# A state-space phase with work moved from VectorE to ScalarE: first convolution tap, layer-norm scaling, expert rows, D times x

## Chip, cores and metric

One core of a Trainium2 chip. The metric is the device time of one launch in microseconds (us), the median of three runs.

## What is computed

An input x of 16 sequences, 128 tokens and 256 features goes through six residual layers, each behind a layer norm (without weights): a Mamba-2 state-space block with its mixture of experts, a WKV cross layer, a switch layer, gated linear attention, an attention over channels, and a gated feed-forward layer with a Hadamard transform. Only the state-space block is touched. Cut to what matters:

```python
h = rmsnorm(x, norm_mamba_w)                 # x: the layer norm's output, 16 x 128 x 256
z, xBC, dt = split(h @ in_proj_w.T)          # 512, 512 + 2 * 64, 8 features
xBC = silu(conv1d(xBC, conv_w, 4 taps, causal) + conv_b)
xs, B, C = split(xBC)
dt = softplus(dt + dt_bias); A = -exp(A_log)
# per head (8) and sequence: state = state * exp(dt * A) + dt * x * B ; y = state @ C
y = scan(...) + D * xs
y = rmsnorm(y * silu(z), ssm_norm_w)
h = y @ out_proj_w.T + x
x_moe = moe(rmsnorm(h, norm_moe_w))          # 8 experts, top 2
```

## The kernel before

The program is six phases one after the other. The first, `mamba_phase`, works on 4 groups of 4 sequences (512 tokens). The scan is written as matrix products within each sequence: a decay matrix of exp(sums of dt * A) for 8 heads, times C B^T masked to the past, times dt x.

Each engine has its own instruction stream in program order, and semaphores tie the streams. A group's work has two parts. `ahead(i, b, s, before)` prepares group i: layer norm, rms norm, transposes, in-projection, dt, convolution, gates. `behind(i, ...)` does the rest for group i, one sequence j after the other. A behind stage is made of 7 slots s. In slot s each engine does the pieces of sequence s, s-1, s-2 and s-3 (`stage_a` to `stage_d`), and among them slot s of `ahead(i + 1)`. So group i+1 is prepared while group i is finished; the opening, `ahead(0)`, runs alone, and behind stage 3 prepares nothing.

VectorE in `ahead`: slot 0 scales four sequences to u_tok (L546); slot 1 and 2 the softplus of dt (L553 to L579), some 25 small steps; slot 3 the taps of convolution tiles 0 and 1 (tile 0 holds B and C, tiles 1 to 4 the 512 features of xs); slot 4 silu of 0 and 1, taps of 2, gate 0; slot 5 gate 1, silu 2, taps of 3; slot 6 taps of 4, gate 2, silu 3 and 4, gate 3. The taps of a tile are one tensor_scalar (L588) and three multiply-adds (L594) of 128x512, into one of two convolution buffers.

VectorE in `behind`: stage_a masks C B^T (gm, L657) and makes xdt (L659); stage_b multiplies the decay (L667); stage_c adds D times x to y, 128 channels at a time (four L674), and multiplies by the gate (L678); stage_d is the scalar steps of the two rms norms and hm (L684, L689, L694), and `stage_d4`, last in the slot, scales the rows for the experts (L701).

ScalarE in `behind`: the exp of the decay (L473), squares (L477, L481), slot 0 the store of the previous group's expert features (L505). In `ahead`: slot 0 the four h_tok (L453), slot 1 h_feat (L458), then pads (L440), tanh of the convolution (L431) and of the gates (L446).

TensorE in slot 0 of `behind`: C B^T of sequence 0, then, once all silu tiles are there, the transposes of xs (L346), bank_d (the sums of dt * A, L353), and the transposes of the previous group's expert rows (L414). In slot 1 after sequence 1's own: the transposes of h_tok (L317), the dt products (L323), in-projection 0 (L304). Then the products for y (L362) and the out-projection (L373, L376) with the other in-projections between them. In-projections 7 and 8 wait for gates 0 and 1, which free their PSUM bank.

GpSimd makes steps_da (L253, 128x1024) for each bank_d, takes the powers -0.5 and adds hm to X. SyncE loads at the start and stores each group's expert rows (L225), once xm_ready says that all four are there. A `link` is a VectorE instruction that signals a semaphore on which VectorE itself then waits, before it reads the result.

Of the kernel before, what the change touches and what calls it, by code (L numbers as in the profile page):

```python
# [25 lines left out]
P = 128  # L26
# [62 lines left out]
def mamba_phase(nc, g):  # L89
# [3 lines left out]
    VEC_START, VEC_AHEAD, VEC_BEHIND = 21, 30, GROUP  # L93
    with ExitStack() as ctx:
# [3 lines left out]
        def ps(name, *shape):  # L98
# [33 lines left out]
        conv = sb("conv", P, 2, GROUP, P)  # L132
# [29 lines left out]
            sem("m_pad_ready"), sem("m_conv_ready"), sem("m_ctanh_ready"), sem("m_feat_ready"))  # L162
        ztanh_ready, gate_ready = sem("m_ztanh_ready"), sem("m_gate_ready")
# [255 lines left out]
        def _(act):  # L419
# [9 lines left out]
            def conv_tanh(i, n):  # L429
                act.wait_ge(conv_ready, i * NCONV + (n + 1))  # L430
                a.activation(tanh[:, n % 2, :], conv[:, n % 2, :, :].rearrange("p a b -> p (a b)"), ACT.Tanh)\  # L431
                    .then_inc(ctanh_ready, 1)
# [9 lines left out]

            def gate_tanh(i, c):
# [4 lines left out]
            def ahead(i, b, s, before):  # L448
                if s == 0:
                    act.wait_ge(rstd_ready, 4 if before else 2)  # L450
                    for j in range(GROUP):
                        act.wait_ge(u_ready, i * GROUP + (j + 1))
# [6 lines left out]
                for kind, n in {1: ((pad, 0), (softplus_exp, 0)),  # L459
                                2: ((pad, 1), (pad, 2)),  # L460
                                3: ((pad, 3), (pad, 4), (conv_tanh, 0), (conv_tanh, 1)),
                                4: ((gate_tanh, 0), (gate_tanh, 1), (conv_tanh, 2)),
                                5: ((gate_tanh, 2), (conv_tanh, 3)),
                                6: ((gate_tanh, 3), (conv_tanh, 4))}.get(s, ()):
                    kind(i, n)

            def behind(i, b, opening, more):
                if opening:
                    act.wait_ge(loaded, LOADS)
# [9 lines left out]
                def stage_d(j):  # L479
                    act.wait_ge(hm_ready, i * GROUP + (j + 1))  # L480
                    a.activation(hm_sq[:], hm[:, j % 2, :], ACT.Square, accum_out=sc[:, j % 2, 2:3]).then_inc(hms_ready, 1)  # L481
                for s in range(SLOTS):
# [6 lines left out]
                    if s == 5 and not opening:  # L489
                        keep_logits(i - 1)  # L490
                    if more:
                        ahead(i + 1, 1 - b, s, 1)
                if not more:
# [16 lines left out]
        def _(dve):  # L510
# [24 lines left out]
            def norm_squares(lo, hi, rstds):  # L535

                dve.wait_ge(rstd_ready, rstds)
                q = slice(lo, hi)
                link(v.tensor_tensor(ms_a[:, q], mean_var[:, q, 1], ln_rstd[:, q], ALU.mult))
                link(v.tensor_tensor(ms_b[:, q], ms_a[:, q], ln_rstd[:, q], ALU.mult))  # L540
                v.tensor_scalar(rms_var[:, q], ms_b[:, q], RMS_EPS, None, ALU.add).then_inc(var_ready, 1)

            def norm_apply(i, b):
                for j in range(GROUP):
                    seq = bass.ds(i * GROUP + j, 1)
                    v.tensor_scalar(u_tok[b][:, j, :], g.X[:, i * GROUP + j, :],  # L546
                                    mean_var[:, seq, 0:1].rearrange("p a b -> p (a b)"), ln_rstd[:, seq],
# [1695 lines left out]
```

## Time and profile before

| what | value |
|---|---|
| median of three runs | 1341.74 us |
| lowest, highest | 1339.62, 1352.96 us |
| the profiled execution, its span | 1340.09 us, 1338.3 us |
| mean granted TensorE clock | 0.897 of full |
| busy in the span: PE, DVE, ACT, POOL | 1112.0, 713.6, 296.3, 293.3 us |
| state-space phase | 0 to about 298 us |
| behind stages 0, 1, 2, 3 begin (xs transposes, L346) | 52.75, 114.52, 181.19, 244.92 us |

The profile names the engines PE (TensorE; PEld is its weight loads), DVE (VectorE), ACT (ScalarE), POOL (GpSimd) and SP (SyncE). A row of the timeline gives start, duration, engine, line, operation, what it writes and reads, count, and in brackets how long the engine had been idle before it and what ended that. Several instructions of one line in a row are merged into one row. Where a buffer of a pair lies in memory that later holds expert weights, its name is moe_w: the odd groups' xs_feat and gate, and one u_tok, show as moe_w.

### The profile page before, as it was taken

To read this page: it belongs to the slowest core of one execution; us is meant where nothing else is said; L and a number is where in the kernel's file an instruction comes from. 1 tells how busy PE (TensorE), PEld (TensorE's weight loads), DVE (VectorE), ACT (ScalarE), POOL (GpSimd) and SP (SyncE) were. 2 spreads that over 40 slices of the span, in tenths; PEclk is the share of its full clock that TensorE was granted. 3 is DMA by queue.
4 is the path that set the end of the run, shared out by engine and by line. 5 is a ranking of instruction groups with operands and counts; after the bars stand their busy time and mean duration, and the time that the engine had idled before them with its cause. 6 is when DMAs were issued, how large, how long until landed. Compare 5 with 4: busy or idle time off the path is not lost. (4 is left out here: it accounts for less than half of the span.)

```text
span 1338.3 us, 16375 instructions
## 1 busy us (share of the span) xinstructions
PE 1112.0 (83%) x5548; PEld 832.2 (62%) x5549; DVE 713.6 (53%) x1516; ACT 296.3 (22%) x601; POOL 293.3 (22%) x332
## 2 busy tenths in 40 slices
PE   4697978773999999994178999579898987799998
PEld 2354545452999999993045655377868675455665
DVE  5785868545222222222887634495866748644322
ACT  2323232210222222220033312203030303211010
POOL 3122232221111111112544200550523320000000
PEclk9887989775999999997579989778898978899999
DMA  6000000005545545453111000300000002100000
GB/s 209 0 1 16 0 16 0 16 27 222 189 165 191 180 173 196 168 185 122 47 48 41 6 1 0 136 1 1 0 0 0 0 0 95 32 1 16 16 16 16
DMA packets 30586, 85.32 MB, mean 64 GB/s; under 512 B 5329, under 2 KB 18642, under 8 KB 23762
## 3 DMA queue, kind: packets, MB, share of 16 engines
q1 hardware_dynamic: 27090, 75.37, 15.9%
q0 software_dynamic: 3456, 9.44, 2.1%
q8 instruction: 22, 0.36, 0.1%
q14 instruction: 18, 0.15, 0.0%
HBM read 75.49 MB, written 9.31 MB: 63 GB/s over the span
## 5 line engine op out<-in xcount | busy, mean ns | idle before, releaser
L979 PEld LDWEIGHTS e_bank_u<-e_x_feat,e_w 128*128 128x128 f32 x1248 | 148.3, 195 | 4.3 <-issue 1.3
L979 PE MATMUL e_bank_u<-e_x_feat,e_w 128*128 128x128 f32 x1248 | 148.8, 279 | 1.8 <-ACT e_x_feat L1003 1.8
L990 PE MATMUL e_bank_o<-moe_w,e_h_feat 128*128 x624 | 141.3, 380 | 0.6 <-DVE e_y_tok L1082 0.6
L990 PEld LDWEIGHTS e_bank_o<-moe_w,e_h_feat 128*128 128x128 f32 x624 | 115.8, 191 | 14.9 <-issue 1.0
L1074 DVE SCALAR_TENSOR_TENSOR e_h_feat<-e_tanh,e_bank_u 128x512 f32<-128x512 f32 x78 | 53.6, 687 | 129.6 <-ACT e_tanh L1011 129.6
L1011 ACT ACTIVATE e_tanh<-e_bank_u 128x512 f32<-128x512 f32 x78 | 46.6, 597 | 214.6 <-PE e_bank_u L979 214.6
L941 POOL DMA_INDIRECT e_x_tok<-xm_rows,e_slot_token x40 | 37.9, 947 | 243.2 <-PE e_bank_x L968 235.5
L1580 POOL TENSOR_TENSOR g_qbd<-g_q_feat,g_head 128x1024 f32<-128x1024 f32 x32 | 72.9, 2283 | 57.5 <-DVE g_q_feat L1770 37.3
L304 PE MATMUL bank_a<-h_feat,win 128*128 128x512 f32 x144 | 74.8, 666 | 10.9 <-DVE gate L612 8.6
L1638 PEld LDWEIGHTS g_bank_y<-g_v_tok,g_att 128*128 128x128 f32 x512 | 66.5, 209 | 2.9 <-issue 2.9
L1082 DVE COPY e_y_tok<-e_bank_o 128x256 f32<-128x256 f32 x39 | 16.5, 424 | 95.5 <-PE e_bank_o L990 95.5
L1638 PE MATMUL g_bank_y<-g_v_tok,g_att 128*128 128x16 f32 x512 | 65.3, 271 | 0.0
L1225 PE MATMUL s_bank_out<-s_w,s_hid 128*128 128x256 f32 x256 | 63.4, 404 | 0.0
L2074 PE MATMUL f_bank_g<-f_n_feat,moe_w 128*128 128x512 f32 x128 | 61.9, 607 | 1.2 <-ACT f_n_feat L2094 1.2
L1215 PE MATMUL s_bank_up<-moe_w,s_w 128*128 (+1 forms) x128 | 58.1, 611 | 3.6 <-ACT s_hid L1278 3.6
L2074 PE MATMUL f_bank_u<-f_n_feat,moe_w 128*128 128x512 f32 x128 | 60.2, 592 | 0.0
L304 PEld LDWEIGHTS bank_a<-h_feat,win 128*128 128x128 f32 x144 | 30.3, 217 | 46.1 <-issue 32.4
L1225 PEld LDWEIGHTS s_bank_out<-s_w,s_hid 128*128 128x128 f32 x256 | 50.1, 201 | 12.4 <-issue 5.6
L1629 PE MATMUL g_bank_s<-g_qbd,g_kt 128*128 128x128 f32 x256 | 39.5, 318 | 20.9 <-DVE g_kt L1782 20.0
L2118 DVE SCALAR_TENSOR_TENSOR f_silu<-f_tanh,f_bank_g 128x512 f32<-128x512 f32 x32 | 22.0, 687 | 63.8 <-ACT f_tanh L2099 63.8
L2084 PE MATMUL f_bank_o<-moe_w,f_hid 128*128 128x256 f32 x256 | 55.9, 379 | 0.0
L1782 DVE TENSOR_TENSOR g_kt<-g_k_feat,g_hop 128x1024 f32<-128x1024 f32 x32 | 53.6, 1676 | 0.1
(367 smaller groups left out, 1881.2 us busy)
## 6 DMA issues: line engine op xcount, KB each, us to landing
e_w<-in_moe_w SPq DMA_DIRECT2D x39, 1024.0 KB, 4.9
moe_w<-in_moe_w SPq DMA_DIRECT2D x8, 1024.0 KB, 8.9
slot_out<-e_y_tok SPq DMA_DIRECT2D x39, 128.0 KB, 1.9
moe_w<-in_ffn_w SPq DMA_DIRECT2D x3, 1024.0 KB, 9.3
xm_rows<-xm_tok SPq DMA_DIRECT2D x4, 512.0 KB, 2.9
k_v_feat<-in_ctx_feat SPq DMA_DIRECT2D x4, 512.0 KB, 4.3
s_w<-in_switch_w SPq DMA_DIRECT2D x2, 1024.0 KB
c_c_tok<-in_ctx SPq DMA_DIRECT2D x4, 512.0 KB, 4.0
```

The source lines that it names most:

```text
L304: last = nc.tensor.matmul(bank_a[(n + 1) % 2][:], win[:, k, start:start + P], h_feat[:, k, :], start=(k == 0), stop=(k == KD - 1))
L979: last = nc.tensor.matmul(bank_u[b][n][:, f, :], w1[b][:, k, P * (HALF * n + f):P * (HALF * n + f + 1)], x_feat[:, b, k, :], start=(k == 0 ...
L990: last = nc.tensor.matmul(bank_o[1 - b][:], h_feat[:, 1 - b, f, :], w2[:, bass.ds(e, 1), f, :].rearrange("p a d -> p (a d)"), start=(f == ...
L1011: nc.scalar.activation(tanh[:, b, n, :], bank_u[b][n][:].rearrange("p f t -> p (f t)"), ACT.Tanh, scale=0.5).then_inc(tanh_ready, 1)
L1074: v.scalar_tensor_tensor(out=h_feat[:, b, HALF * n:HALF * (n + 1), :].rearrange("p f t -> p (f t)"), in0=tanh[:, b, n, :], scalar=1.0, in1 ...
L1215: last = nc.tensor.matmul(bank_up[f % 2][:], w1[:, k, P * f:P * f + P], g.xm_feat[:, k, bass.ds(i * GT, GT)], start=(k == 0), stop=(k == K ...
L1225: last = nc.tensor.matmul(bank_out[j % 2][:], hid[:, f, P * j:P * j + P], w2[:, f, :], start=False, stop=(f == KF - 1))
L1580: p.tensor_tensor(qbd[:, u % 2], bc(q_feat[:, k, tok].rearrange("p (n t) -> p n t", n=NBLK).unsqueeze(2), [P, NBLK, GH, BLK]), bc(head[:]. ...
L1638: last = nc.tensor.matmul(bank_y[j // 2][:, j % 2, col:col + HK], att[:, u % 2, h].rearrange("p n t -> p (n t)"), v_tok[:, j, col:col + HK ...
L1782: v.tensor_tensor(kt[:, u % 2].rearrange("p i (j t) -> p i j t", t=BLK), bc(k_feat[:, k, P * j:P * j + P].rearrange("p (j t) -> p j t", t= ...
L2074: last = nc.tensor.matmul(bank[f % 2][:], w[:, k, P * f:P * f + P], n_feat[:, k, :], start=(k == 0), stop=(k == KD - 1))
L2084: last = nc.tensor.matmul(bank_o[j % 2][:], hid[:, f, P * j:P * j + P], w2h[:, f, :], start=(f == 0), stop=(f == KF - 1))
```

## The change

On ScalarE instead of VectorE: the first tap of each tile (`first_tap`), the layer-norm scaling of u_tok (as scale times x plus bias, the bias being minus mean times rstd, a new small VectorE step `ln_bias`), the scaling of the expert rows (`stage_d4`). D times x is made by ScalarE for a whole group into a new buffer xsd (`skip`, four of 128x512 a group, two at the end of slot 6 of `ahead`, two in slot 0 of `behind`), and stage_c adds it in one VectorE instruction of 128x512. Four convolution buffers instead of two. On ScalarE the scaling of u_tok stands in slot 0 after those two skip products and ahead of the h_tok, and waits for both powers (rstd_ready) as the h_tok do.

```diff
@@ -90,7 +90,8 @@
     NPROJ = NCONV + CI
-    VEC_START, VEC_AHEAD, VEC_BEHIND = 21, 30, GROUP
+    CONVS = 4
+    VEC_START, VEC_AHEAD, VEC_BEHIND = 23, 26, GROUP
     with ExitStack() as ctx:
@@ -129,7 +130,9 @@
         xpad = sb("xpad", P, CI + 1, GROUP, PAD + P)
-        conv = sb("conv", P, 2, GROUP, P)
+        conv = sb("conv", P, CONVS, GROUP, P)
+        xsd = [sb(f"xsd{b}", P, CI, GT) for b in range(2)]
+        ln_bias = sb("ln_bias", P, SEQS)
         tanh = sb("tanh", P, 2, GT)
@@ -160,6 +163,7 @@
             sem("m_pad_ready"), sem("m_conv_ready"), sem("m_ctanh_ready"), sem("m_feat_ready"))
+        tap_ready, xsd_ready = sem("m_tap_ready"), sem("m_xsd_ready")
         ztanh_ready, gate_ready = sem("m_ztanh_ready"), sem("m_gate_ready")
@@ -428,7 +432,7 @@
                 act.wait_ge(conv_ready, i * NCONV + (n + 1))
-                a.activation(tanh[:, n % 2, :], conv[:, n % 2, :, :].rearrange("p a b -> p (a b)"), ACT.Tanh)\
+                a.activation(tanh[:, n % 2, :], conv[:, n % CONVS, :, :].rearrange("p a b -> p (a b)"), ACT.Tanh)\
                     .then_inc(ctanh_ready, 1)
@@ -440,6 +444,18 @@
 
+            def first_tap(i, n):
+                act.wait_ge(proj_used_a, i * NCONV + (n + 1))
+                if n >= CONVS:
+                    act.wait_ge(feat_ready, i * (2 + CI) + (2 if n == CONVS else n - CONVS + 2))
+                m = n - 1 if n else CI
+                a.activation(conv[:, n % CONVS], xpad[:, m, :, 0:P], ACT.Identity, scale=conv_w[:, m, 0:1],
+                             bias=conv_b[:, m:m + 1]).then_inc(tap_ready, 1)
+
+            def skip(i, b, c):
+                act.wait_ge(feat_ready, i * (2 + CI) + (c + 3))
+                a.activation(xsd[b][:, c, :], xs_feat[b][:, c, :], ACT.Copy, scale=d_skip[:, c:c + 1]).then_inc(xsd_ready, 1)
+
             def gate_tanh(i, c):
@@ -448,6 +464,10 @@
                     act.wait_ge(rstd_ready, 4 if before else 2)
+                    for j in range(GROUP):
+                        seq = bass.ds(i * GROUP + j, 1)
+                        a.activation(u_tok[b][:, j, :], g.X[:, i * GROUP + j, :], ACT.Identity, scale=ln_rstd[:, seq],
+                                     bias=ln_bias[:, seq]).then_inc(u_ready, 1)
                     for j in range(GROUP):
@@ -457,16 +477,19 @@
                 for kind, n in {1: ((pad, 0), (softplus_exp, 0)),
-                                2: ((pad, 1), (pad, 2)),
-                                3: ((pad, 3), (pad, 4), (conv_tanh, 0), (conv_tanh, 1)),
+                                2: ((pad, 1), (first_tap, 0), (pad, 2), (first_tap, 1)),
+                                3: ((pad, 3), (first_tap, 2), (pad, 4), (first_tap, 3), (conv_tanh, 0), (conv_tanh, 1)),
                                 4: ((gate_tanh, 0), (gate_tanh, 1), (conv_tanh, 2)),
-                                5: ((gate_tanh, 2), (conv_tanh, 3)),
+                                5: ((gate_tanh, 2), (first_tap, 4), (conv_tanh, 3)),
                                 6: ((gate_tanh, 3), (conv_tanh, 4))}.get(s, ()):
                     kind(i, n)
+                if s == 6:
+                    if not before:
+                        act.wait_ge(loaded, LOADS)
+                    skip(i, b, 0)
+                    skip(i, b, 1)
 
             def behind(i, b, opening, more):
-                if opening:
-                    act.wait_ge(loaded, LOADS)
 
@@ -479,6 +502,12 @@
                     a.activation(hm_sq[:], hm[:, j % 2, :], ACT.Square, accum_out=sc[:, j % 2, 2:3]).then_inc(hms_ready, 1)
+
+                def stage_d4(j):
+                    if j == 0 and not opening:
+                        act.wait_ge(xm_stored, i * 16)
+                    act.wait_ge(r_ready, i * 2 * GROUP + (2 * j + 2))
+                    a.activation(xm_tok[:, j, :], hm[:, j % 2, :], ACT.Copy, scale=sc[:, j % 2, 3:4]).then_inc(xm_ready, 1)
                 for s in range(SLOTS):
@@ -488,8 +517,13 @@
                         keep_logits(i - 1)
+                    if s == 0:
+                        skip(i, b, 2)
+                        skip(i, b, 3)
                     if more:
                         ahead(i + 1, 1 - b, s, 1)
+                    for stage, j in stages(s, (stage_d4, 3)):
+                        stage(j)
                 if not more:
@@ -536,16 +570,11 @@
                 q = slice(lo, hi)
+                link(v.scalar_tensor_tensor(out=ln_bias[:, q], in0=mean_var[:, q, 0], scalar=-1.0, in1=ln_rstd[:, q],
+                                            op0=ALU.mult, op1=ALU.mult))
                 link(v.tensor_tensor(ms_a[:, q], mean_var[:, q, 1], ln_rstd[:, q], ALU.mult))
...
                 v.tensor_scalar(rms_var[:, q], ms_b[:, q], RMS_EPS, None, ALU.add).then_inc(var_ready, 1)
-
-            def norm_apply(i, b):
-                for j in range(GROUP):
-                    seq = bass.ds(i * GROUP + j, 1)
-                    v.tensor_scalar(u_tok[b][:, j, :], g.X[:, i * GROUP + j, :],
-                                    mean_var[:, seq, 0:1].rearrange("p a b -> p (a b)"), ln_rstd[:, seq],
-                                    ALU.subtract, ALU.mult).then_inc(u_ready, 1)
 
@@ -581,18 +610,12 @@
                 for n in tiles:
-                    dve.wait_ge(proj_used_a, i * NCONV + (n + 1))
-                    if n >= 2:
-                        dve.wait_ge(feat_ready, i * (2 + CI) + n)
-                    m = n - 1 if n else CI
-                    ins = v.tensor_scalar(conv[:, n % 2], xpad[:, m, :, 0:P], conv_w[:, m, 0:1], conv_b[:, m:m + 1],
-                                          ALU.mult, ALU.add)
-                link(ins)
+                    dve.wait_ge(tap_ready, i * NCONV + (n + 1))
                 for k in range(1, TAPS):
...
                         m = n - 1 if n else CI
-                        ins = v.scalar_tensor_tensor(out=conv[:, n % 2], in0=xpad[:, m, :, k:k + P],
-                                                     scalar=conv_w[:, m, k:k + 1], in1=conv[:, n % 2],
+                        ins = v.scalar_tensor_tensor(out=conv[:, n % CONVS], in0=xpad[:, m, :, k:k + P],
+                                                     scalar=conv_w[:, m, k:k + 1], in1=conv[:, n % CONVS],
                                                      op0=ALU.mult, op1=ALU.add)
@@ -604,7 +627,7 @@
                     v.scalar_tensor_tensor(out=out, in0=tanh[rows, n % 2, :], scalar=1.0,
-                                           in1=conv[rows, n % 2, :, :].rearrange("p a b -> p (a b)"),
+                                           in1=conv[rows, n % CONVS, :, :].rearrange("p a b -> p (a b)"),
                                            op0=ALU.add, op1=ALU.mult).then_inc(feat_ready, 1)
@@ -616,8 +639,6 @@
                         norm_squares(0, GROUP, 1)
-                    norm_apply(i, b)
-                    if not before:
                         norm_stats(GROUP, SEQS, x_rest_loaded)
@@ -670,11 +691,9 @@
                     dve.wait_ge(y_ps, i * GROUP + (j + 1))
-                    for c in range(CI):
-                        ins = v.scalar_tensor_tensor(out=y_feat[:, c, :], in0=xs_feat[b][:, c, tok],
-                                                     scalar=d_skip[:, c:c + 1], in1=bank_y[:, c, :],
-                                                     op0=ALU.mult, op1=ALU.add)
-                    link(ins)
+                    if j == 0:
+                        dve.wait_ge(xsd_ready, i * CI + CI)
+                    link(v.tensor_tensor(y_feat[:], bank_y[:], xsd[b][:, :, tok], ALU.add))
                     v.scalar_tensor_tensor(out=yg[:, j % 2, :, :], in0=y_feat[:], scalar=0.5, in1=gate[b][:, :, tok],
@@ -686,6 +705,10 @@
                     dve.wait_ge(r_ready, i * 2 * GROUP + (2 * j + 1))
+                    if j >= 2:
+                        dve.wait_ge(xm_ready, i * GROUP + (j - 1))
+                    elif not opening:
+                        dve.wait_ge(xm_ready, i * GROUP)
                     v.scalar_tensor_tensor(out=hm[:, j % 2, :], in0=bank_o[:, 0:D], scalar=sc[:, j % 2, 1:2],
@@ -694,19 +717,12 @@
 
-                def stage_d4(j):
-                    if j == 0 and not opening:
-                        dve.wait_ge(xm_stored, i * 16)
-                    dve.wait_ge(r_ready, i * 2 * GROUP + (2 * j + 2))
-                    v.tensor_scalar(xm_tok[:, j, :], hm[:, j % 2, :], sc[:, j % 2, 3:4], None, ALU.mult).then_inc(xm_ready, 1)
                 for s in range(SLOTS):
...
                         ahead(i + 1, 1 - b, s, 1)
-                    for stage, j in stages(s, (stage_d4, 3)):
-                        stage(j)
                 assert link.n == VEC_BEHIND + (VEC_AHEAD if more else 0), link.n
```

## Rows read from the trace of the kernel before

**Rows 1.** Busy time of each engine in two stretches, with TensorE's granted clock (PEclk):
```profile
core 0: us, PE busy (x) PEld busy (x) DVE busy (x) ACT busy (x) POOL busy (x), PEclk, DMA share, GB/s
0.00:298.00 298.00, 226.26 (x1008) 143.02 (x1009) 201.43 (x449) 83.33 (x161) 75.78 (x89) 0.88 0.09 31
...
128.00:130.00 2.00, 2.00 (x3) 0.82 (x3) 1.37 (x3) 0.00 (x0) 0.00 (x0) 0.50 0.00 0
```

**Rows 2.** VectorE in order of time: start, duration, line, operation, idle time before:
```profile
144.62 0.69 DVE L659 TENSOR_TENSOR xdt<-bank_x,dt 128x512 f32<-128x512 f32 x1 [0.29 <-PE bank_x L346]
145.22 1.11 DVE L674 SCALAR_TENSOR_TENSOR y_feat<-moe_w,d_skip,bank_y 128x128 f32<-128x128 f32 x4
146.37 0.69 DVE L678 SCALAR_TENSOR_TENSOR yg<-y_feat,moe_w 128x512 f32<-128x512 f32 x1
...
148.91 1.00 DVE L588 TENSOR_SCALAR conv<-xpad,conv_w,conv_b 128x512 f32<-128x512 f32 x2
149.94 4.32 DVE L594 SCALAR_TENSOR_TENSOR conv<-xpad,conv_w,conv 128x512 f32<-128x512 f32 x6
...
166.77 0.15 DVE L684 TENSOR_SCALAR sc<-bank_o 128x1 f32<-128x1 f32 x1
...
172.71 0.35 DVE L701 TENSOR_SCALAR xm_tok<-hm,sc 128x256 f32<-128x256 f32 x1
172.98 0.15 DVE L684 TENSOR_SCALAR sc<-bank_o 128x1 f32<-128x1 f32 x1
...
186.59 1.90 DVE L667 TENSOR_TENSOR decay<-decay,gm 128x1024 f32<-128x1024 f32 x1 [2.27 <-ACT decay L473]
```

**Rows 3.** The first tap by its line (count, min/median/max ns), then line groups:
```profile
L588 DVE TENSOR_SCALAR conv<-xpad,conv_w,conv_b x20: 536/540/2120, 31.6 to 238.6; 128x512 f32<-128x512 f32 x20
...
L659 DVE TENSOR_TENSOR xdt<-bank_x,dt 128x512 f32<-128x512 f32 x16 | 11.0, 686 | 2.5 <-PE bank_x L346 2.1
```

**Rows 4.** TensorE in order of time, groups 1 and 2 of four:
```profile
115.42 3.62 PE L353 MATMUL bank_d<-steps_da,after 128*128 128x512 f32 x4
...
121.36 1.88 PE L353 MATMUL bank_d<-steps_da,after 128*128 128x512 f32 x4
...
125.53 2.29 PE L323 MATMUL bank_a<-win,h_feat 128*128 128x8 f32 x16 [1.41 <-ACT h_feat L458]
...
133.93 0.66 PE L346 MATMUL bank_x<-ident,moe_w 128*128 128x128 f32 x4
...
160.66 1.97 PE L376 MATMUL bank_o<-wout,yg 128*128 128x256 f32 x8
164.89 1.98 PE L304 MATMUL bank_a<-h_feat,win 128*128 128x512 f32 x4 [2.25 <-DVE gate L612]
169.17 1.05 PE L373 MATMUL bank_o<-ones,yg 128*128 128x1 f32 x8 [2.30 <-ACT yg L477]
...
181.19 1.12 PE L346 MATMUL bank_x<-ident,xs_feat 128*128 128x128 f32 x4 [5.31 <-DVE xs_feat L606]
...
191.72 1.95 PE L323 MATMUL bank_a<-win,h_feat 128*128 128x8 f32 x16 [1.40 <-ACT h_feat L458]
...
196.86 0.66 PE L346 MATMUL bank_x<-ident,xs_feat 128*128 128x128 f32 x4
```

**Rows 5.** ScalarE in order of time, starts of groups 0 and 1:
```profile
59.25 1.02 ACT L473 ACTIVATE decay<-bank_d 128x1024 f32<-128x1024 f32 x1 [1.42 <-PE bank_d L353]
...
121.71 1.70 ACT L453 ACTIVATE h_tok<-u_tok,rms_rstd 128x256 f32<-128x256 f32 x4
...
124.22 1.26 ACT L458 ACTIVATE h_feat<-bank_a,norm_w 128x512 f32<-128x512 f32 x2
```

**Rows 6.** ScalarE in a later phase: two Identities with scale and bias columns:
```profile
926.54 1.45 ACT L1725 ACTIVATE g_y_feat<-g_bank_p,g_beta,g_gamma 128x512 f32<-128x512 f32 x2 [3.32 <-PE g_bank_p L1664]
```

**Rows 7.** Opening, order of time: ScalarE's gate tanh, VectorE's first tap:
```profile
47.93 0.60 ACT L446 ACTIVATE gate_t<-bank_a 128x512 f32<-128x512 f32 x1 [3.81 <-PE bank_a L304]
...
47.99 0.54 DVE L588 TENSOR_SCALAR conv<-xpad,conv_w,conv_b 128x512 f32<-128x512 f32 x1
```

## The prediction

> **What bounds the kernel now.** I read the busy times by stretch first: the state-space phase is the first 298 us of a 1338.3 us span, and in it VectorE is busy 201 us, ScalarE 83 us, TensorE 226 us, partly at half clock [rows 1]. Nothing else in the program is edited, so the change can move only this phase, and ScalarE has room in it as an average. An average decides nothing here, because the phase is a chain that changes hands, so the timelines of the three engines were laid beside each other, over one period (silu of tile 4 to the next one, 114.4 to 181.1 us, behind stage 1).
>
> Slots 0 to 2 belong to TensorE and ScalarE. VectorE waits there: 2.27 us for the decay [rows 2], and TensorE waits 1.41 us for h_feat before the dt products [rows 4]. ScalarE runs without a gap from the four h_tok (121.71) to h_feat (124.22), with the exp of sequence 1 between them [rows 5]. From h_feat on TensorE's order is fixed, and what it does at 125.53 to 133.93 sets VectorE's start of each later step. VectorE still waits 0.29 us for xdt of sequence 3 at 144.62 [rows 2].
>
> Slots 3 to 6 belong to VectorE: after 144.62 it has hardly a wait, while TensorE waits 2.25 us for a gate, 2.30 us for yg2 and 5.31 us for the last silu [rows 4]. Time taken off VectorE here is worth its full length; time put on ScalarE between the h_tok and h_feat costs its full length.
>
> **What the change takes off VectorE.** Skip term: four instructions of 128x128 take 145.22 to 146.37, 1.15 us start to start [rows 2]. One 128x512 addition with one operand in PSUM replaces them; xdt has that shape and takes 0.69 us [rows 3], with 0.04 us to the next start 0.73. It saves 0.42 us. Sequence 0's lies before the xdt wait, so it buys only a longer wait. Three count: 1.26 us.
> First taps: two together take 148.91 to 149.94, 1.03 us [rows 2]; one alone is 0.54 us [rows 3]. 1.03 + 3 x 0.55 = 2.68 us.
> Expert rows: 172.71 to 172.98, 0.27 us each [rows 2]; three lie before the last silu: 0.81 us.
> Layer-norm scaling: it is followed by the 2.27 us wait for the decay [rows 2]. Worth nothing; if that cover were gone its four instructions would count.
> Together 4.75 us per group, in behind stages 0, 1 and 2: 14.25 us.
>
> Can TensorE follow? Before the scalar step of sequence 2 (166.77) VectorE has saved 1.26 + 1.03 + 0.55 + 0.54 = 3.4 us, so it comes at 163.4; the product it waits for ends at 160.66 + 1.97 = 162.63 [rows 2, 4]. It just can. For sequence 3 TensorE's last product starts when yg2 is there: 169.17 - 3.4 = 165.8. At full clock it takes 0.92 + 1.97 = 2.9 us [rows 4] and lands at 168.7; VectorE comes at 172.98 - 3.4 - 0.55 - 0.27 = 168.8. Even again. At the pace before (169.17 to about 172.7) it lands near 169.4, and some 0.7 us of the gain is lost. In groups that today wait for this product, a full clock gives up to 0.7 us more. So 4.0 to 5.4 us, and I take 4.75, because TensorE's two waits ahead of that product get shorter, not longer.
>
> **What it adds to ScalarE, and where that is on the path.** Between the store of the expert features and the h_tok of slot 0 come two skip products and four scalings. A skip product has a scale column, as h_feat, two of which take 1.26 us with 0.57 us start to start [rows 5]: 1.14 us. A scaling is an Identity with two columns. Two of them on 512 elements take 1.45 us, so 0.67 us start to start, 0.10 us more than with one column [rows 6, 5]; h_tok has 256 elements and one column at 0.40 us (1.70 us for four) [rows 5], so 0.50 us each and 2.0 us for four. Bounds for one: 0.40 (the second column is free) and 0.67 us. Sum 3.1 us (2.7 to 3.8). The exp of sequence 1 and h_feat queue behind it, dt waits for h_feat, and everything on TensorE waits behind dt. In behind stage 0 the exp had 1.42 us of idle before it [rows 5], so only 1.7 us arrives; in stages 1 and 2 I take the full 3.1 us. Sum +7.9 us. Stage 3 prepares no group and pays nothing.
>
> The other ScalarE additions have cover. First taps 0 to 3 fit between the pads of slots 2 and 3, first tap 4 comes about 3 us before VectorE wants it, the expert rows and skips 0 and 1 of slot 6 end before the xm transposes, which wait for TensorE's 3.62 us of bank_d [rows 4]. Gone that cover, each delays by its 0.4 to 0.67 us. The new waits on VectorE (tap_ready, xsd_ready, xm_ready before hm) are met by work at least a slot older. Store and router DMAs keep their order. POOL's queue is unchanged.
>
> **The opening (ahead of group 0).** There is no older group to hide in. One more linked instruction for the bias (0.2 us) and four scalings after the rms power (2.0 us) delay everything by 2.2 us. The first tap of tile 1 queues behind pad 2 and ends 0.7 us after dt is done; then one VectorE instruction meets POOL's steps_da, as a first tap does today (2.12 us instead of 0.54) [rows 3]. Two first taps less and 0.7 us of waiting more leave conv 0 and 1 late by 1.7 us. A rule bears on that stretch: the Trainium skill, GPSIMD Engine Reference, Specifications, says GpSimd contends with VectorE instructions in a two-port mode or with two SBUF inputs; the multiply-add that now stands there has two SBUF inputs, so it would be stretched too. By the rule the opening costs what I say next; if it were not stretched, about 1.4 us less.
> Then first tap 4 stands on ScalarE behind the gate tanh that waits for TensorE. Gate 0 is 1.7 - 0.55 = 1.1 us late, so the tanh starts at 49.0 instead of 47.93 and the tap ends at 50.3. VectorE, which went on at 47.99 + 0.58 = 48.57 [rows 7], goes on at 50.3: +1.7 us for the opening, though VectorE itself would be about even. Bounds 0 (tanh earlier, at full clock) and 2.2 us.
>
> **The clock.** At 125.53 to 133.93 the granted clock falls to 0.50 (1.2 GHz) [rows 1]; from dt to the transposes that is 8.40 us, against 5.14 us for the same work at 191.72 to 196.86 [rows 4]. The engine had waited 1.4 us in both cases. With 3.1 us more idle there, I take stage 2 as falling too: +3.3 us; stage 0, with 1.7 us more, as not. Bounds: -3.3 us (stage 1 stays up too) with neither added, +3.3 us more if stage 0 falls. The Trainium skill, TensorE: Matmul & The Clock Gate, HAM oscillation, says that idle gaps between bursts throttle the array again each time. By that rule all three starts fall and the sum is 3.3 us higher.
>
> **Sum.** 1.7 + 7.9 - 14.25 + 3.3 = -1.4 us. The profiled execution took 1340.1 us; that gives 1338.7, say 1339 us. The median of the three runs is 1341.74, 1.6 us above it. Stage 3's skip terms may give up to 0.5 us more.
>
> **Rivals.** (1) Faster: the clock stays up. TensorE's shorter waits in slots 4 to 6 keep it from falling: the extra 3.3 us is not paid, stage 1 gains 3.3, three bank_d at 1.88 instead of 3.62 us give 5.2, and the gain per group is 5.4: 1338.7 - 3.3 - 3.3 - 5.2 - 2.0 = 1325 us; half of it 1331. For it: the waits of 2.25 and 2.30 us shrink. Against it: the 5.31 us one before bank_d stays about as long, since TensorE also finishes earlier. 0.14.
> (2) The other side, slower: the clock falls in stage 0 too. +3.3, and with TensorE late for the last product (4.0 us a group) +2.2: 1344 us. It decides if the clock falls at stage 0's longer wait ahead of dt (1.4 + 1.7 us). For it: 1.4 us was enough in stage 1. Against: 1.4 us was not in stages 0 and 2. 0.25.
> (3) The change doesn't unload VectorE: it waits for ScalarE's queue instead (first tap 4 behind yg2 and gate tanh, in every group as in the opening). Half of the 14.25 us gone: 1346 us. Against it: about 3 us of margin in the loop. 0.06.
> Forecast: 0.55.
>
> **Range and chances.** 1330 to 1346 takes in the bounds of the gain per group (2.2 us each way), of the clock (3.3), of the scalings and of the opening. Its own range is 1333 to 1343. A measurement of this kernel tells about 1%, 13.4 us, from no change: faster needs under 1328.3, which only the full rival 1 or an error of its size gives: 0.09. Slower needs over 1355, beyond every rival: 0.04. Same 0.87.
>
> **What would show it.** VectorE's wait for dt grows by 2 to 3 us a group; L458 starts about 3 us later behind the last silu; the taps of tile 4 in the opening wait for ScalarE; half clock around dt in stages 1 and 2; the phase ends within 5 us of 298. I am wrong if the exp of sequence 1 isn't pushed back, or if VectorE's waits for the products grow by what it saved.

## The result, and the profile after

The changed kernel took 1351.94 us (median of 11 runs, 1345.52 to 1357.77) against 1339.62 us for the kernel before in 11 runs beside it: a ratio of 1.0079, 95% interval 1.0053 to 1.0105. It is slower by 0.8%, that is 10.6 us (7.1 to 14.1); the medians differ by 12.3. Here and below the ratios are taken over a kernel's faster group of runs where its runs fall into two groups, the medians over all of them. The forecast was 1339 us in a range of 1330 to 1346: "within 1%" holds by the size, but the sign is wrong and the time lies above the range.

The profiled execution of the kernel after took 1347.3 us, 4.6 us under its median; that of before, 1340.09 us, lies at its own. The traces therefore show a smaller difference than the medians. The profiled execution of the kernel after is also the one with the highest mean granted clock, 0.898, where the other ten had 0.886 to 0.892: TensorE's clock fell less in it than it usually does in this kernel. First the stretch of the phase and two starts of a step, the view of [rows 1] (columns as there):

```profile
0.00:302.00 302.00, 228.79 (x1008) 143.22 (x1009) 175.48 (x351) 121.48 (x230) 76.36 (x89) 0.88 0.09 31
128.00:138.00 10.00, 8.46 (x29) 5.41 (x30) 1.52 (x3) 2.71 (x5) 0.00 (x0) 0.53 0.01 2
196.00:204.00 8.00, 7.65 (x32) 5.12 (x34) 1.52 (x3) 1.01 (x3) 0.00 (x0) 0.57 0.01 2
```

VectorE gave up 26 us and 98 instructions, ScalarE took on 38 us, and the phase ends later. TensorE's granted clock is near half behind stages 1 and 2.

ScalarE behind stage 1, the stretch of [rows 5] (start, duration, line, operation, idle before):

```profile
120.90 1.02 ACT L496 ACTIVATE decay<-bank_d 128x1024 f32<-128x1024 f32 x1 [4.14 <-PE bank_d L357]
122.29 1.26 ACT L539 ACTIVATE moe_w<-bank_a,moe_norm_w 128x512 f32<-128x512 f32 x2 [0.37 <-PE bank_a L418]
123.45 1.33 ACT L457 ACTIVATE xsd<-moe_w,d_skip 128x512 f32<-128x512 f32 x2
124.67 2.07 ACT L469 ACTIVATE u_tok<-X,ln_bias,ln_rstd 128x256 f32<-128x256 f32 x4
126.64 1.70 ACT L473 ACTIVATE h_tok<-u_tok,rms_rstd 128x256 f32<-128x256 f32 x4
128.23 1.01 ACT L496 ACTIVATE decay<-bank_d 128x1024 f32<-128x1024 f32 x1
129.14 1.25 ACT L478 ACTIVATE h_feat<-bank_a,norm_w 128x512 f32<-128x512 f32 x2
```

The two skip products and the four scalings stand ahead of the h_tok and of h_feat: 123.45 to 126.64 is 3.2 us. TensorE over the same group, the view of [rows 4]:

```profile
62.27 1.55 PE L321 MATMUL bank_a<-ident,h_tok 128*128 128x128 f32 x8 [0.77 <-ACT h_tok L473]
65.43 2.01 PE L327 MATMUL bank_a<-win,h_feat 128*128 128x8 f32 x16 [1.61 <-ACT h_feat L478]
...
116.33 1.12 PE L350 MATMUL bank_x<-ident,moe_w 128*128 128x128 f32 x4 [5.53 <-DVE moe_w L629]
...
127.28 1.62 PE L321 MATMUL bank_a<-ident,h_tok 128*128 128x128 f32 x8 [2.31 <-ACT h_tok L473]
130.44 3.58 PE L327 MATMUL bank_a<-win,h_feat 128*128 128x8 f32 x16 [1.54 <-ACT h_feat L478]
133.88 3.76 PE L308 MATMUL bank_a<-h_feat,win 128*128 128x512 f32 x4
...
168.16 1.88 PE L308 MATMUL bank_a<-h_feat,win 128*128 128x512 f32 x4
171.46 1.05 PE L377 MATMUL bank_o<-ones,yg 128*128 128x1 f32 x8 [1.41 <-ACT yg L500]
...
183.20 1.11 PE L350 MATMUL bank_x<-ident,xs_feat 128*128 128x128 f32 x4 [5.04 <-DVE xs_feat L629]
```

In stage 1 two waits in a row stand where one stood: 2.31 us for h_tok, which the kernel before did not have, then 1.54 us for h_feat. From the xs transposes at 116.33 to dt at 130.44 is 14.1 us; before it was 11.0 (114.52 to 125.53, the first of them not among the rows shown). Later in the group the waits shrink as foreseen: for the gate from 2.25 us to nothing, for yg2 from 2.30 to 1.41 [rows 4]. Who waits for whom, as totals (total us, count, longest):

```profile
DVE dtw L582 <- PE bank_a L327: 27.9, 4, 9.3
DVE sc L703 <- PE bank_o L380: 14.3, 6, 5.0
PE bank_a L321 <- ACT h_tok L473: 24.5, 4, 19.5
```

In the kernel before the three were 15.7 us (4 waits), 6.3 (5) and 16.2 (1, the opening). VectorE waits 12.2 us more for dt and 8.0 us more for the output products. Of the 12.2 us 2.0 lie in the opening and 1.7, 4.4 and 4.0 behind stages 0, 1 and 2. Of the 8.0 us 5.3 lie in stage 3, which prepares no group; 1.0, 1.1 and 0.65 lie in stages 0 to 2, where it bounds the loop.

TensorE's timelines laid beside each other give the account of the phase (us; forecast from the sum's terms; "behind its dt" is the start of the xs transposes of sequence 2):

| at | before | after | shift | step of the shift | forecast of the step |
|---|---|---|---|---|---|
| stage 0, first xs transposes | 52.75 | 55.11 | +2.36 | +2.36 | +1.7 |
| behind its dt | 66.62 | 72.27 | +5.65 | +3.29 | +1.7 |
| stage 1, first xs transposes | 114.52 | 116.33 | +1.81 | -3.84 | -4.75 |
| behind its dt | 133.93 | 139.62 | +5.69 | +3.88 | +3.1 |
| stage 2, first xs transposes | 181.19 | 183.20 | +2.01 | -3.68 | -4.75 |
| behind its dt | 196.86 | 204.77 | +7.91 | +5.90 | +6.4 |
| stage 3, first xs transposes | 244.92 | 248.64 | +3.72 | -4.19 | -4.75 |
| first product of the next phase | 299.88 | 303.63 | +3.75 | +0.03 | 0 |

The phase comes out 3.75 us longer in these two executions, where -1.4 was forecast. Another 3.45 us arise by the end of the spans (1338.3 and 1345.5 us) in phases whose code is the same.

### The profile page after: what moved, and what is told of

Same layout as the page of the kernel before. It is cut to its first block and busy times, and to the rows that moved or that the text cites. A ratio compares the mean times of both kernels' runs of the same rounds, so it can differ in the third digit from the quotient of the medians.

```text
span 1345.5 us, 16355 instructions
## 1 busy us (share of the span) xinstructions
PE 1114.1 (83%) x5548; PEld 830.3 (62%) x5549; DVE 687.2 (51%) x1418; ACT 334.3 (25%) x669; POOL 293.1 (22%) x332
## 3 DMA queue, kind: packets, MB, share of 16 engines
q1 hardware_dynamic: 27090, 75.37, 15.9%
```

## The experiments

My theory after the comparison: two additions on ScalarE (scalings and skips ahead of h_feat) cost their full length, each of the three starts of a step loses TensorE's clock on top, and the rest of the change does what it should. Rivals: the loss is the clock alone, so that products put into TensorE's waits bring it back; or it lies in the later phases. The kernels whose label begins with p_ hold the phase alone; by their traces the phase's timelines are those of the whole kernel up to where the clock falls.

**The phase alone, before and after** (everything behind the phase replaced by a store of X)

```diff
         mamba_phase(nc, g)
-        ...
+        nc.all_engine_barrier()
+        store_phase(nc, g)
```

> State-space phase of the kernel before alone: the mixture of experts and all phases behind it are left out, and X is stored. Yardstick for the other phase-alone kernels. In the whole kernel this phase ends at 298 us, with the store some 305 us. If the later phases are what spreads the runs (1334.6 to 1353 us), these agree within 2 us; if this phase spreads them, by 10 us or more.

> State-space phase of the changed kernel alone, the rest left out as in p_before. Theory A (all of the loss is in this phase): 8 to 11 us over p_before. Theory B (the phase loses what the two traces show up to 298 us, the rest of the 10.6 us comes from later phases or their start): 3 to 5 us over p_before.

Measured: 308.66 us (307.84 to 313.38, 5 runs) and 315.94 us (313.34 to 321.66, 4 runs); as ratios to the whole kernel before on the same chip 0.2298 (0.2280 to 0.2315) and 0.2347 (0.2325 to 0.2368). The difference is 6.6 us by the ratios, 7.3 by the medians. It lies between the two expectations. By its size most of the 10.6 us is in the phase, and more of it than the 3.75 us of the two traces. But the two intervals together leave some 3 to 10 us for the difference, so neither expectation is excluded, and whether any of the loss is in the later phases stays open. The runs of p_before spread over 5.5 us, between the 2 and the 10 expected, so this phase spreads by itself. Its profiled execution took 313.38 us, 4.7 over its median.

**Layer-norm scaling back on VectorE, the rest of the change kept** (p_u; p_u_again is the same kernel on another chip)

```diff
-    a.activation(u_tok[b][:, j, :], g.X[:, i * GROUP + j, :], ACT.Identity,
-                 scale=ln_rstd[:, seq], bias=ln_bias[:, seq]).then_inc(u_ready, 1)
...
+    v.tensor_scalar(u_tok[b][:, j, :], g.X[:, i * GROUP + j, :],
+                    mean_var[:, seq, 0:1].rearrange("p a b -> p (a b)"), ln_rstd[:, seq],
+                    ALU.subtract, ALU.mult).then_inc(u_ready, 1)
```

> p_after with the layer-norm scaling back on VectorE (and no bias step). Theory 1 (ScalarE's queue ahead of h_feat is the cost, and the longer wait of TensorE drops its clock): 2.0 us less in each of stages 0 to 2 and in the opening, and 1 to 4 us less at half clock: 9 to 12 us under p_after, so under p_before. Theory 2 (the gain of VectorE is simply not on the path): under 3 us from p_after.

> p_u once more, since its four runs fell into 294.8 and three of 309 to 313 us. If the two levels are places where the clock falls, both come again, with a mean clock near 0.894 and near 0.84; the step between is 15 us or more.

Measured: 312.58, 309.41, 294.77, 311.40 and 292.31, 309.81, 298.88, 308.42 us. All eight: median 308.9, mean 304.7, against 315.94 and 316.7 for the changed phase: 7 us by the medians, 12 by the means. All eight lie under all four runs of the changed phase (313.34 us and more), so the direction is sure; the size, 9 to 12 us expected, is not, because one kernel spreads over 20 us. p_u_again was to show two levels with a step of 15 us or more; its 292.31 and 308.42 us lie 16 us apart, but 298.88 us (clock 0.866) lies between them, so there are more than two levels. Two traces show where the spread arises. The same stretch of work (last silu of stage 3 to the last router product), in the p_u_again execution of 292.31 us and in the p_u execution of 312.58 us:

```profile
235.00:278.00 43.00, 32.25 (x198) 22.57 (x197) 19.61 (x33) 14.29 (x28) 13.85 (x15) 0.94 0.06 19
```

```profile
243.00:299.00 56.00, 45.14 (x200) 32.86 (x199) 19.53 (x33) 14.31 (x28) 13.85 (x15) 0.68 0.06 19
```

VectorE, ScalarE and GpSimd are busy alike; TensorE's clock is 0.94 in the one and 0.68 in the other, and the stretch is 13 us longer. Its last output product for a sequence, first at full and then at half clock:

```profile
270.90 1.97 PE L380 MATMUL bank_o<-wout,yg 128*128 128x256 f32 x8
```

```profile
289.40 3.70 PE L380 MATMUL bank_o<-wout,yg 128*128 128x256 f32 x8
```

**Skips 2 and 3 behind h_feat**

```diff
-                    if s == 0:
+                    if more:
+                        ahead(i + 1, 1 - b, s, 1, lambda: (skip(i, b, 2), skip(i, b, 3)))
+                    elif s == 1:
                         skip(i, b, 2)
                         skip(i, b, 3)
-                    if more:
-                        ahead(i + 1, 1 - b, s, 1)
```

(ahead calls the skips right after h_feat; stage 3, which prepares nothing, runs them in slot 1.)

> p_after with skip products 2 and 3 moved from slot 0 to behind h_feat in slot 1. Theory 1: 1.1 us less ahead of h_feat in stages 0 to 2, 3 to 5 us under p_after. Theory 2: within 1.5 us of p_after.

Measured: 307.43 us (306.47 to 309.24), 8.5 us under the changed phase, where 3 to 5 were expected. The queue was to give 3 x 1.1 = 3.3 us. The two profiled executions lie 6.3 us apart: from the xs transposes to dt they differ by 1.3, 1.2 and -0.1 us in stages 0 to 2 (2.4 in all), from dt to the next xs transposes by 1.9, which is the clock, and stage 3 with the end by 2.4. The rest is small. So the expectation had the direction; that the clock is all of what it lacked isn't shown.

**Both edits together**

> State-space phase alone (the rest left out, as in p_before): p_after with the layer-norm scaling on VectorE and skip products 2 and 3 behind h_feat. Nothing new stands on ScalarE ahead of h_feat; VectorE still saves taps, skip additions and expert rows. Theory 1 (ScalarE's queue ahead of h_feat took the gain): 300 to 303 us, 6 to 8 us under p_before (308.7). Theory 3 (how often the clock falls decides, whatever the queue): between 305 and 312 us, no better than p_skip (307.4).

Measured: 300.04 us (297.11 to 303.84), as expected by theory 1; 15.9 us under the changed phase and 8.6 under the phase before.

**And the first tap of tile 4 ahead of the gate tanh**

```diff
-    5: ((gate_tanh, 2), (first_tap, 4), (conv_tanh, 3)),
+    5: ((first_tap, 4), (gate_tanh, 2), (conv_tanh, 3)),
```

> p_both with first tap 4 ahead of gate tanh 2 on ScalarE. If the tap's place in the opening costs what was forecast (1.7 us, with VectorE otherwise even), 1 to 2 us under p_both; if that wait is hidden, the same.

Measured: 296.44 us (295.22 to 299.39), 3.6 us less than p_both where 1 to 2 were expected; by the ratios to the kernel before (0.2217, 0.2198 to 0.2236, and 0.2230, 0.2208 to 0.2253) the two aren't clear of each other. The xs transposes of stage 0 begin 1.2 us earlier (first fence p_both, second p_both_tap), and the h_tok transposes 3.3 us earlier, because in this execution the stage's start is at full clock (0.66 us for four transposes instead of 1.12 and 1.02):

```profile
51.91 1.12 PE L350 MATMUL bank_x<-ident,xs_feat 128*128 128x128 f32 x4 [2.71 <-DVE xs_feat L632]
...
57.09 1.02 PE L350 MATMUL bank_x<-ident,xs_feat 128*128 128x128 f32 x4
60.29 1.04 PE L321 MATMUL bank_a<-ident,h_tok 128*128 128x128 f32 x8
```

```profile
50.72 0.66 PE L350 MATMUL bank_x<-ident,xs_feat 128*128 128x128 f32 x4 [1.51 <-DVE xs_feat L632]
53.44 0.66 PE L350 MATMUL bank_x<-ident,xs_feat 128*128 128x128 f32 x4
57.02 1.04 PE L321 MATMUL bank_a<-ident,h_tok 128*128 128x128 f32 x8
```

**Only the layer-norm scaling on ScalarE, in the kernel before**

```diff
+    a.activation(u_tok[b][:, j, :], g.X[:, i * GROUP + j, :], ACT.Identity,
+                 scale=ln_rstd[:, seq], bias=ln_bias[:, seq]).then_inc(u_ready, 1)
...
-    norm_apply(i, b)
```

(The small step ln_bias on VectorE comes with it.)

> State-space phase alone of the kernel before, with only the layer-norm scaling moved to ScalarE ahead of h_tok. VectorE's removed part lies in a wait, so nothing is gained. Theory 1 (queue ahead of h_feat): 2.2 us in the opening and 0.6, 2.0 and 1.7 us in stages 0 to 2, and up to 3 us of half clock: 6 to 10 us over p_before (308.7), 315 to 319 us. Rival (the clock alone makes the difference, and the scaling is covered): within 2 us of p_before.

Measured: 317.48 us (316.58 to 320.26), 8.8 us over the phase before, as expected. This one part costs about as much as the whole change (315.94 us; the two intervals overlap). Its profiled execution (320.26 us) lies 7.6 us behind that of p_before at the first xs transposes of stage 3: 4.1 us of it arose in the opening and between xs transposes and dt, 3.0 between dt and the xs transposes of sequence 2, where the clock falls, and 0.5 elsewhere. So the queue and the clock both have a share; the durations had given 6.5 us for the queue. TensorE in its stage 1:

```profile
129.18 1.54 PE L318 MATMUL bank_a<-ident,h_tok 128*128 128x128 f32 x8 [1.08 <-ACT h_tok L458]
132.34 3.58 PE L324 MATMUL bank_a<-win,h_feat 128*128 128x8 f32 x16 [1.62 <-ACT h_feat L463]
```

The wait for h_tok is there without the skips.

**Constant products in TensorE's waits.** p_warm adds 12 of them to the changed phase ahead of the h_tok transposes; p_before_fill and p_both_fill add 6 there and 16 ahead of the xs transposes, to the phase before and to p_both_tap.

```diff
+                    if before:
+                        for k in range(12):
+                            nc.tensor.matmul(bank_a[k % 2][:, 0:P], g.after[:], g.upto[:], start=True, stop=True)
                     for j in range(GROUP):
```

> p_after (315.9 us) with 12 products of constants (128x128, result never used) on TensorE between the wait for the old transposes and those of h_tok, in stages 0 to 2, so that TensorE doesn't stand still there. Theory clock (the half clock behind the longer wait costs 5 to 6 us over three stages): 309 to 312 us. Theory queue alone (the wait itself, not the clock behind it): 315 to 317 us.

> State-space phase alone of the kernel before, with the same fillers as p_both_fill. It says what the clock's falls at those two waits are worth without the change. Theory clock: 300 to 304 us and runs within 1.5 us of each other; rival (VectorE bounds slots 3 to 6, and the falls lie under it): 306 to 309 us.

> p_both_tap with 6 such products ahead of the h_tok transposes and 16 ahead of the wait for the last silu. If the clock's falls behind the silu and h_tok waits are worth as much as the queue, 292 to 297 us (one run of p_u took 294.8 at a mean clock of 0.894 against 0.834 to 0.849 for 309 to 313); if fillers only delay, above p_both_tap.

Measured: p_warm 313.41 us (309.12 to 314.8), 2.5 under the changed phase, between its two expectations and not clear of noise. p_before_fill 311.24 us (309.3 to 312.54), 2.6 over the phase before, though its mean clock rose from 0.87 to 0.90; if the clock alone were the cost it would have gained 5 to 9. p_both_fill 295.91 us (295.25 to 296.26, clock 0.905) against 296.44: the same, but all runs within 1 us. In p_warm dt stayed at full clock in its stage 1 (second line; the first are the 12 constant products, 24 instructions), and the clock fell only behind it:

```profile
125.86 2.84 PE L320 MATMUL bank_a<-upto,after 128*128 128x128 f32 x24
...
131.49 1.95 PE L330 MATMUL bank_a<-win,h_feat 128*128 128x8 f32 x16 [1.61 <-ACT h_feat L481]
```

In p_warm's profiled execution dt came 0.7, 1.2 and 1.3 us later behind the xs transposes than in that of p_after, 3.1 us in all, and the stretches behind dt took 3.2 us less: the products cost in front what they gave back behind. In p_before_fill the six products ahead of the h_tok transposes stood where the phase before has no wait at all, and the clock fell all the same in stage 1:

```profile
125.89 1.50 PE L316 MATMUL bank_a<-upto,after 128*128 128x128 f32 x12
...
129.62 2.46 PE L326 MATMUL bank_a<-win,h_feat 128*128 128x8 f32 x16 [1.36 <-ACT h_feat L463]
```

So products in the waits raise the mean clock, and what they bring lies between a gain of 2.5 us and a loss of 2.6, since they also delay what stands behind them. The rival that the loss is the clock alone fails: with the clock raised p_warm stays within 2.5 us of the changed phase, while both edits to the queue took 15.9 us off. How the clock's falls go with the queue is counted further down.

**The whole kernel with scaling on VectorE, skips behind h_feat and the tap moved**

> The whole kernel with the change, but the layer-norm scaling on VectorE, skip products 2 and 3 behind h_feat and first tap 4 ahead of gate tanh 2. By the phase alone (p_both_tap 296.4 against p_before 308.7): 12 us under the kernel before, ratio 0.991, 1328 us. If later phases take some back by how the clock falls there, a ratio of 0.993 to 0.997.

Measured: 1324.57 us (median of 6 runs, 1313.3 to 1331.85) against 1338.0 for the kernel before beside it (11 runs): ratio 0.9881, interval 0.9837 to 0.9924. It is faster than both kernels, by 1.2% than the one before; the ratio expected, 0.991, lies in the interval. In the profiled execution (1331.85 us) ScalarE behind stage 1 runs the four h_tok right after the expert features, and the skips behind h_feat:

```profile
116.05 1.27 ACT L537 ACTIVATE moe_w<-bank_a,moe_norm_w 128x512 f32<-128x512 f32 x2
117.21 1.70 ACT L469 ACTIVATE h_tok<-u_tok,rms_rstd 128x256 f32<-128x256 f32 x4
119.13 1.02 ACT L494 ACTIVATE decay<-bank_d 128x1024 f32<-128x1024 f32 x1 [0.23 <-PE bank_d L357]
120.05 1.26 ACT L474 ACTIVATE h_feat<-bank_a,norm_w 128x512 f32<-128x512 f32 x2
121.19 1.34 ACT L457 ACTIVATE xsd<-moe_w,d_skip 128x512 f32<-128x512 f32 x2
```

VectorE's total wait for dt is back at 16.2 us, 15.7 before:

```profile
DVE dtw L585 <- PE bank_a L327: 16.2, 4, 5.0
```

## Why the prediction was wrong, by its steps

The order of work on ScalarE and what queues behind it were right. Three terms were not: the gain on VectorE (2.5 us too large), the clock at stage 0, put at nothing (1.7 us, and 0.8 more in stage 1), and the spread between executions, for which the sum had no term (4.6 us). 3.45 us in later phases have no cause shown.

**What ScalarE's additions last: right.** To the next start, four scalings take 1.97 us (2.0 said) and two skips 1.22 (1.14 said); a first tap lasts 0.80 us. From the expert features' start to h_feat's it is 6.85 us for 3.66 in stage 1, 3.2 us more (3.1 said). From the xs transposes to dt TensorE took 1.6 us more in stage 0 (1.7 said), 3.1 in stage 1 and 2.6 in stage 2 (3.1 said). The mechanism, the exp of sequence 1 and h_feat queued behind them and everything on TensorE behind dt, is in the rows above, and p_u_only and p_skip show it part by part.

**The opening: right in kind, over-priced by 0.4 to 0.7 us.** VectorE waited for first tap 4 behind the gate tanh as foreseen, 1.77 us:

```profile
50.92 2.33 DVE L617 SCALAR_TENSOR_TENSOR conv<-xpad,conv_w,conv 128x512 f32<-128x512 f32 x3 [1.77 <-ACT conv L452]
```

The h_tok of group 0 came 3.28 us later instead of 2.2, 1.35 us of it because VectorE had conv_b only at 12.85 us in this execution instead of 11.50; the bias step and the scalings account for 1.93. The same 1.35 us stand in the 2.36 us by which the xs transposes came later; without them some 1.0 us is left where 1.7 was forecast. The pair alone bears that out: p_after's came 1.16 us after p_before's (53.86 and 52.70), with conv_b 0.18 us earlier. So the 0.7 us by which the traces exceed the forecast are the load's. The multiply-add that met GpSimd's steps_da was stretched, as the prediction took it: the first six take 5.96 us. Before, it was the first taps that met it, and the six took 4.32. The mend (tap ahead of the tanh) was visible in the prediction's own figures, and it brings the xs transposes 1.2 us forward.

**VectorE's gain: mis-sized, 11.7 us for 14.25.** The steps down in the table are 3.84, 3.68 and 4.19 us. The new instructions last what was said: the skip addition takes 0.71 us from start to start (0.73 said).

```profile
150.92 0.68 DVE L696 TENSOR_TENSOR y_feat<-bank_y,xsd 128x512 f32<-128x512 f32 x1
151.63 0.69 DVE L697 SCALAR_TENSOR_TENSOR yg<-y_feat,moe_w 128x512 f32<-128x512 f32 x1
...
175.57 0.16 DVE L703 TENSOR_SCALAR sc<-bank_o 128x1 f32<-128x1 f32 x1 [1.07 <-PE bank_o L380]
```

What failed is "Even again" for sequence 3's product: TensorE ran it in 3.16 us, not 1.97, and VectorE waited 1.07 us for it at 175.57. In stages 0 to 2 these waits grew by 1.0, 1.1 and 0.65 us, 2.7 us together, and the gain fell short by 2.5. The prediction had priced this at 0.7 us a group, as an end of its bounds and in rival 2, and took full clock all the same, although the pace before (2.54 us at 170.09) already was not full clock. With the queue mended the gain was 12.2 us by the medians (p_before 308.66 to p_both_tap 296.44) and 10.9 by the ratios on their two chips, clock included.

**The clock: a term put at nothing.** The text took one more start at half clock (stage 2) and named stage 0 as "not". Stage 2 came as said: dt took 3.11 us and the step 5.90 for 6.4. In stage 0 the granted clock fell too, to 0.50 from 67.5 to 70.0 us, with 0.87 from 70.0 to 72.3, and the stretch behind dt took 1.7 us more. Stage 0 before, then stages 0 and 2 after (dt of stage 0 after is shown above):

```profile
61.48 1.95 PE L323 MATMUL bank_a<-win,h_feat 128*128 128x8 f32 x16 [1.40 <-ACT h_feat L458]
66.62 0.66 PE L346 MATMUL bank_x<-ident,xs_feat 128*128 128x128 f32 x4
```

```profile
72.27 0.66 PE L350 MATMUL bank_x<-ident,xs_feat 128*128 128x128 f32 x4
...
196.35 3.11 PE L327 MATMUL bank_a<-win,h_feat 128*128 128x8 f32 x16 [1.61 <-ACT h_feat L478]
...
204.77 0.66 PE L350 MATMUL bank_x<-ident,xs_feat 128*128 128x128 f32 x4
```

One profiled execution of each label; the last column says whether skips 2 and 3, the scalings or both stand ahead of h_feat:

| from dt to sequence 2's xs transposes, us | stage 0 | stage 1 | stage 2 | ahead of h_feat |
|---|---|---|---|---|
| before | 5.14 | 8.40 | 5.14 | nothing new |
| p_before | 6.83 | 5.14 | 8.44 | nothing new |
| p_before_fill | 6.83 | 8.40 | 5.14 | nothing new |
| p_both | 6.79 | 6.82 | 5.14 | nothing new |
| p_both_tap | 6.84 | 8.40 | 5.14 | nothing new |
| p_both_fill | 6.83 | 6.82 | 5.14 | nothing new |
| full_both_tap | 8.40 | 5.14 | 6.83 | nothing new |
| after | 6.84 | 9.18 | 8.42 | both |
| p_after | 6.82 | 8.42 | 8.42 | both |
| p_warm | 6.79 | 6.83 | 6.83 | both |
| p_skip | 6.77 | 6.84 | 8.17 | scalings |
| p_u_only | 8.42 | 8.13 | 6.84 | scalings |
| p_u | 6.83 | 8.43 | 8.42 | skips |
| p_u_again | 6.72 | 6.73 | 6.77 | skips |

The row of [rows 1] shows 0.50 for 128 to 130 us alone; from 125.5 to 134 the granted clock was 0.60. It isn't all or nothing: 6.8 us stands for a clock that falls and comes back within the stretch. And the argument was drawn from one execution: p_before, which has the waits of the kernel before, shows stage 0 down in part, stage 2 down and stage 1 up, the opposite of the profile of before. The same 1.4 us wait went both ways. What the additions ahead of h_feat change is how often it falls: with nothing new there 8 of 21 starts kept the full clock (5.14 us), with an addition there none of 21 (one execution a label, so the shares are rough), and the mean goes from 6.56 to 7.51 us, some 2.9 us over three stages. That is what the oscillation rule of the Trainium skill, TensorE: Matmul & The Clock Gate, HAM oscillation, had said, and the prediction had set it aside at 3.3 us. The traces agree with it in the changed phase, where the clock fell in part or wholly behind all six starts of after and p_after, though with 1.7 us in stage 0 and not 3.3; they don't agree with it as a rule for every gap, since 8 starts behind waits of about 1.4 us kept the full clock.

"Stage 3 pays nothing" came out even only by two things that cancel. The stage gained 2.75 us by 271 to 282, and then lost 2.8 us again. 1.7 us of that are the output product of sequence 2, which ran at half clock, 3.66 us for the 1.97 of before at 281.23; 0.5 is the next one, 3.49 for 2.96 us, and the rest is small, 0.15 us of it the last expert row, now on ScalarE (0.51 for 0.35 us).

```profile
282.20 3.66 PE L380 MATMUL bank_o<-wout,yg 128*128 128x256 f32 x8
...
298.40 3.55 PE L406 MATMUL bank_g<-gate_w,moe_w 128*128 128x8 f32 x16 [1.56 <-ACT moe_w L539]
```

**The account.** Against 1339 the median is 13 us over. In the phase the traces show 5.1 us of it: opening 0.7, start of stage 0 1.6, start of stage 1 0.8, start of stage 2 -0.5, gains 0.9 + 1.1 + 0.6. 3.45 us are in later phases of the traces, with no cause shown. 4.6 us is what the median of after lies above its own profiled execution. The sum was made against a single execution, and its range had no term for that: apart from p_both_fill the phase-alone kernels spread by 3 to 20 us over their runs. A range with such a term (4.6 us) would have reached 1350.6 us, still 1.3 short of the median.

**The rivals.** Rival 2 is what came: clock down in stage 0 and TensorE late for the last product. Its mechanism held. Its price, 1344 us, is 3 us under the profiled execution of after, 1347.3, which is about the 3.45 us of the later phases, and 8 under the median. Rival 1 did not come. Without the additions ahead of h_feat its time was reached (1324.57 us for 1325), but by luck of the number and not by its mechanism, a clock that stays up: full_both_tap has stage 0 at 8.40 us and p_both_tap stage 1. Rival 3 came only in the opening.

The two additions ahead of h_feat and the tap behind the tanh cost p_after less p_both_tap, 19.5 us by the medians and 17.4 by the ratios, in this form. The terms of the sum for them were 1.7 + 7.9 + 3.3 = 12.9 us.

What stays open: why the clock falls at the same wait in one execution and not in the next; what the later phases owe; and how the 19.5 us divide between queue and clock, beyond the some 10 us that the durations give for the queue and the opening.

## What to carry to other kernels

Before moving work to an engine that is 28% busy (ScalarE, 83 of 298 us), read what is queued behind the place in its order, not its share: 3.2 us ahead of h_feat delayed dt by 1.6 to 3.1 us a group, with more falls of the clock on top, while in the traces with the same skips behind h_feat dt comes as early behind the xs transposes as before (8.7, 11.0 and 10.8 us in p_both_tap; 8.7, 11.0 and 10.5 before). Put moved work behind the instruction that another engine waits for, and leave it where it was if its old place is covered by a wait (the scaling stood ahead of VectorE's 2.27 us of idle time and was worth nothing there). Where TensorE's clock goes both ways at the same wait, make the sum against the median of several executions and give the clock its own term in the range.

## What the runs showed of the hardware

One unchanged kernel of about 300 us ran between 292.31 and 312.58 us, with mean granted clocks from 0.834 to 0.894; the same stretch of it took 43 and 56 us, with the other engines' busy times alike. Constant products in the waits brought the mean clock of p_both_tap from 0.87 to 0.905 and the spread from 4.2 to 1.0 us, but no shorter median. A higher mean clock isn't a shorter time: p_before_fill had 0.90 and was 2.6 us slower than p_before with 0.87.
